# Flamingo block on one core: the first expert group in two parts, and the tail reordered with batch 0 ahead of batch 1

## The chip, the cores and the metric

The kernel runs on one core of a Trainium2 chip. The metric is the device time of one execution in microseconds. Before the change it is 463.04 us, the median of three runs (459.29, 463.04, 464.19). One execution was profiled; its own time is 460.48 us, with a span of 458.7 us in the trace.

## The reference

Four blocks in a row work on `x` of shape (2, 512, 128), each added with a tanh gate. `ctx` has shape (2, 77, 128).

```
x = x + tanh(g_xattn[0]) * perceiver_attention(ctx, layernorm(x), ...)    # 16 heads of 64, softmax over 589 keys
x = x + tanh(g_ffn[0])   * moe(layernorm(x), ...)                         # 64 experts, top 8, at most 64 tokens each
x = x + tanh(g_xattn[1]) * bidaf_attention(layernorm(x), ctx, ...)        # L1_xattn
x = x + tanh(g_ffn[1])   * task_mixed_ffn(layernorm(x), ...)              # L1_ffn

def L1_xattn(hc, hq):      # per batch
    Sim = (hc @ w1)[:, :, None] + (hq @ w2)[:, None, :] + einsum(hc * w3, hq) + b_sim
    hq_hat = softmax(Sim, axis=2) @ hq
    hc_bar = softmax(max(Sim, axis=2)) @ hc           # one row per batch
    return concat[hc, hq_hat, hc * hq_hat, hc * hc_bar] @ W_qv + b_qv

def L1_ffn(x):             # per batch
    g = mean_over_tokens(relu(x @ gate_w1.T + gate_b1) @ gate_w2.T + gate_b2)   # 8 numbers
    mW1 = W1 + sum_e g[e] * TW1[e];  mb1 = b1 + g @ Tb1
    mW2 = W2 + sum_e g[e] * TW2[e];  mb2 = b2 + g @ Tb2
    return gelu(x @ mW1.T + mb1) @ mW2.T + mb2
```

## The kernel before

There is one program, written by hand for each engine, with semaphores between them; an engine works strictly in the order in which its calls stand. The 1,024 tokens are 8 tiles of 128 rows, tiles 0 to 3 being batch 0 and 4 to 7 batch 1. `xs` holds the running sum.

The first block runs over 16 units of two heads and one batch (to about 298 us of the span). Then the router picks experts, and the mixture runs over 8 groups of 8 experts. For each group VectorE builds a table of which token goes to which slot (`build_take`), TensorE turns it into token numbers (`slot_tokens`, `slot_columns`), VectorE converts them (`save_tokens`), and GpSimd gathers the rows with four indirect DMAs (`gather`) into `xr`. TensorE transposes them (`turn_gathered`), ScalarE copies the result to `xg` (`save_gathered`), TensorE multiplies by the gate and up weights (eight experts, two passes each, inside `group`), ScalarE and VectorE make `hh` of it, TensorE multiplies by the down weights, and VectorE splits the result into `ehi` and `elo`, which `scatter` adds to the output with tables of where each slot goes (`even_give` on ScalarE in two activations, `odd_give` on VectorE). Group 2's token numbers come out of the body of group 0, group 3's out of group 1's.

The tail is everything behind the last scatter: `turn_out` and `add_experts` put the mixture into `xs`, then the third and the fourth block. Both first normalise `xs`: `measure_batch` on VectorE, `root_half` on ScalarE (square root, so another function table than the exponentials and the gelu), and then either `normalise_zero` (VectorE, batch 0) or `invert_second` with `normalise_second` (ScalarE, batch 1). `turn_batch` transposes a batch. In the third block `similarities`, `score`, `weigh`, `turn_weights` and `attend` are the attention, `turn_best`, `spread_best`, `batch_mean` and `fold_mean` make `hc_bar` and fold it into the weights `wc`, and `features` adds three products to a bank that `feature_bias` has begun with the bias (a product with one row of ones). In the fourth, `gate`, `rectify`, `gate_sums`, `gate_rows`, `blend_gates` and `mix_biases` make the eight gate numbers, `mix` multiplies the task weights by them (once for `mw1`, once for `mw2`, per batch), `up` and the gelus follow, and `down` gives the output tiles, four per batch. In the tail TensorE mixes the weights of both batches before it begins the output tiles of either. `keep_clock(n)` is a filler: n products of ones, two passes each, into a bank that nobody reads.

## Time and profile before

| | |
|---|---|
| time, median of 3 (lowest, highest) | 463.04 us (459.29, 464.19) |
| the profiled execution's own time | 460.48 us |
| its span in the trace | 458.7 us |
| busy, share of the span: TensorE, VectorE, ScalarE, GpSimd | 94%, 64%, 62%, 49% |
| mean granted clock of TensorE | 0.97 of full speed |
| chain that ended last: TensorE, VectorE, GpSimd | 79%, 9%, 3% |

A busy share is an average over stages. In the page, the chain is followed back from the last instruction to what released each step. A clock of 1.00 is 2.4 GHz and 0.50 is 1.2 GHz; a value between them is a mean over a window in which it changed. In a timeline, the bracket is the idle time of the engine before that instruction and what ended it. A float32 product is two passes, so the trace shows 16 for the eight experts of a group; a transpose is one pass.

### The profile page before, as it was taken

The page shows a single profiled execution, that of the slowest core. Times are in us where ns is not written, and L with a number is a line of the kernel's source. Part 1 is how long each engine was busy: PE and PEld are TensorE (multiplying, and loading weights), DVE is VectorE, ACT ScalarE, POOL GpSimd, SP SyncE. Part 2 cuts the span into 40 slices and gives each one's busy share as a digit, 9 for nine tenths or more (in the row PEclk, how much of TensorE's full clock was granted, in tenths as well). Part 3 has the DMA queues.
Part 4 walks back from the last instruction along what each step waited for, and adds up shares of the span by engine and source line. Part 5 has one row for each costly group of instructions (what it writes and reads, how often), then busy time and mean ns, then how long its engine had stood idle before and what let it go on. Part 6 is the DMA issues. An engine that isn't in the chain of part 4 may idle for free.

```text
span 458.7 us, 6938 instructions
## 1 busy us (share of the span) xinstructions
PE 431.6 (94%) x2516; PEld 289.4 (63%) x2516; DVE 295.7 (64%) x548; ACT 285.8 (62%) x510; POOL 225.5 (49%) x167
## 2 busy tenths in 40 slices
PE   8779999999999999999999999998589998999997
PEld 6546656665675775765676564585357776767546
DVE  6875765866766766676586577877587665564531
ACT  3655867867776776786786774232648877554341
POOL 7408449757757856856766676303457530000000
PEclk9968999999999999999999999999799999987999
DMA  7700001001011011001000101057568997700001
GB/s 218 192 1 18 2 0 40 3 25 41 0 31 41 3 30 40 9 23 42 30 3 23 31 1 30 0 124 166 150 194 227 261 272 169 143 1 1 0 1 46
DMA packets 21382, 30.21 MB, mean 66 GB/s; under 512 B 7523, under 2 KB 13925, under 8 KB 21349
## 3 DMA queue, kind: packets, MB, share of 16 engines
q1 hardware_dynamic: 19813, 26.63, 21.9%
q0 software_dynamic: 1536, 3.15, 3.0%
q8 instruction: 20, 0.33, 0.3%
q14 instruction: 13, 0.11, 0.1%
HBM read 28.28 MB, written 1.43 MB: 65 GB/s over the span
## 4 chain that ended last, share of the span: by engine, by line
PE 79%; DVE 9%; POOL 3%; issue 3%; ACT 3%; DMA 2%; DVEq 0%; POOLq 0%
PE psum L1450 15%; PE psum L1412 8%; PE psum L1438 8%; PE psum L1439 8%; PE psum L1656 5%; PE psum L1393 4%; PE psum L1464 3%; PE psum L1476 3%; POOL xr L557 3%; PE psum L1340 2%; PE psum L1798 2%; PE psum L1827 2%; PE psum L1713 2%; PE psum L1854 2%; PE psum L1844 2%
## 5 line engine op out<-in xcount | busy, mean ns | idle before, releaser
L610 ACT ACTIVATE pt<-psum 128x512 f32<-128x512 f32 (+1 forms) x160 | 93.4, 595 | 72.0 <-PE psum L1439 69.7
L943 DVE TENSOR_REDUCE nmax<-psum 128x1 f32<-128x592 f32 x128 | 96.1, 773 | 32.8 <-PE psum L1412 32.6
L519 POOL TENSOR_TENSOR psm<-psm,pt 128x1024 f32<-128x1024 f32 (+1 forms) x47 | 111.9, 2380 | 7.6 <-ACT pt L610 2.1
L1450 PE MATMUL psum<-pt,vv 128*64 128x512 f32 (+1 forms) x320 | 75.2, 598 | 0.0
L1412 PE MATMUL psum<-kk,qq 128*128 128x296 f32 x256 | 61.8, 323 | 6.9 <-ACT qq L638 4.3
L1438 PE MATMUL psum<-qq,kk 128*128 128x512 f32 (+1 forms) x160 | 66.4, 415 | 0.3 <-issue 0.3
L515 POOL TENSOR_TENSOR psm<-pt 128x1024 f32<-128x1024 f32 x16 | 38.0, 2375 | 58.4 <-ACT pt L610 58.4
L1439 PE MATMUL psum<-qlm,ko 68*128 68x512 f32 (+1 forms) x160 | 64.7, 404 | 0.0
L1412 PEld LDWEIGHTS psum<-kk,qq 128*128 128x128 f32 x256 | 45.1, 194 | 30.0 <-issue 16.9
L557 POOL DMA_INDIRECT xr<-rows,tok x32 | 35.2, 1100 | 26.7 <-DVE tok L1094 18.8
L1450 PEld LDWEIGHTS psum<-pt,vv 128*64 128x64 f32 (+1 forms) x320 | 21.4, 137 | 41.1 <-issue 36.7
L931 DVE TENSOR_TENSOR kk<-psum,kk 64x589 fp32r<-64x589 f32 x32 | 24.7, 770 | 32.6 <-ACT kk L616 32.1
L949 DVE TENSOR_TENSOR qlm<-psum,mask 4x512 fp32r<-4x512 f32 x32 | 21.8, 682 | 21.6 <-PE psum L1426 21.1
L1438 PEld LDWEIGHTS psum<-qq,kk 128*128 128x128 f32 (+1 forms) x160 | 29.6, 185 | 4.7 <-issue 2.0
L507 POOL TENSOR_TENSOR onorm<-osb,rsum 128x512 f32<-128x512 f32 x13 | 16.6, 1273 | 30.8 <-DMA rsum<-shares 30.8
L1439 PEld LDWEIGHTS psum<-qlm,ko 68*128 68x128 f32 (+1 forms) x160 | 29.5, 184 | 1.0 <-issue 0.2
L1340 PE MATMUL psum<-ones_f 128*128 128x128 f32 x196 | 28.6, 296 | 1.1 <-POOL ones_f L436 1.1
L1340 PEld LDWEIGHTS psum<-ones_f 128*128 128x128 f32 x196 | 26.8, 210 | 4.1 <-issue 2.8
L616 ACT ACTIVATE kk<-psum 64x589 fp32r<-64x589 f32 x32 | 21.1, 658 | 7.3 <-PE psum L1381 5.3
L755 ACT ACTIVATE gsq<-queue,minus_slot 128x1024 f32<-128x1024 uint8 x16 | 18.3, 1146 | 7.1 <-DMA queue<-places 3.6
L937 DVE TENSOR_TENSOR qlm<-psum,qq 64x512 fp32r<-64x512 f32 x32 | 22.0, 688 | 1.0
L1656 PE MATMUL psum<-give,ehi 128*128 128x512 f32 x56 | 18.9, 420 | 2.6 <-DVE elo L1144 2.6
(264 smaller groups left out, 739.7 us busy)
## 6 DMA issues: line engine op xcount, KB each, us to landing
wgu<-in_wgu_dram SPq DMA_DIRECT2D x8, 768.0 KB, 7.4
tw<-in_tw_dram SPq DMA_DIRECT2D x16, 256.0 KB, 6.9
queue<-places SPq DMA_DIRECT2D x16, 256.0 KB, 5.0
rsum<-shares SPq DMA_DIRECT2D x26, 128.0 KB, 3.0
wdn<-in_wdn_dram SPq DMA_DIRECT2D x8, 384.0 KB, 4.9
wx<-in_wqkv_dram SPq DMA_DIRECT2D x8, 192.0 KB, 3.1
xs<-in_x_dram SPq DMA_DIRECT2D x2, 256.0 KB, 3.3
...
```

The source lines that it names most:

```text
L515: pool.tensor_tensor(psm[b][:, :, :], pt[b][:, 0, :, :], pt[b][:, 1, :, :], ALU.add)\
L519: pool.tensor_tensor(psm[b][0:w, :, :], psm[b][0:w, :, :], pt[b][0:w, jt, :, :], ALU.add)\
L557: pool.indirect_dma_start(out=xr[g % 3][:, p, :], out_offset=None, in_=token_rows, in_offset=bass.IndirectOffsetOnAxis(ap=tok[g % 3][:, p: ...
L610: act.activation(pt[u % 2][0:w, jt, h, :], sbank[h][0:w, :], ACT.Exp, scale=SCALE)\
L931: dve.tensor_tensor(kk[b][DH:P, h, 0:KV], xb(c, 0)[DH * h:DH * (h + 1), 0:KV], kk[b][0:DH, h, 0:KV].bitcast(F32), ALU.subtract).then_inc(s ...
L943: dve.tensor_reduce(nmax[:, c % 2, r // TILES, r % TILES:r % TILES + 1], xb(c, j).rearrange("p (a n) -> p a n", a=2)[:, :, 0:KH], AX.XY, A ...
L1340: pe.matmul(bank(k)[:, 0:P], ones_f[:, :], ones_f[:, :], start=True, stop=True)
L1412: ins = pe.matmul(xb(c, j)[:, N * a:N * a + KH], qq[b][:, h, P * t:P * (t + 1)], kk[b][:, h, first_key:first_key + KH], start=True, stop=True)
L1438: pe.matmul(sbank[h][0:w, :], kk[b][:, h, P * jt:P * jt + w], qq[b][:, h, :], start=True, stop=False)
L1439: pe.matmul(sbank[h][0:w, :], ko[b][0:DH + TILES, h, P * jt:P * jt + w], qlm[b][0:DH + TILES, h, :], start=False, stop=True).then_inc(sem( ...
L1450: ins = pe.matmul(obank[DH * h:DH * (h + 1), :], vv[b][0:w, jt, DH * h:DH * (h + 1)], pt[b][0:w, jt, h, :], start=(jt == 0), stop=(jt == J ...
L1656: ins = pe.matmul(bank(k), part[:, p, :], give[p][:, 512 * k:512 * (k + 1)], start=False, stop=last and part is elo)
```

## The change

In the first expert group, the four gathers signal in two pairs. TensorE transposes the first pair, ScalarE copies that half, and TensorE multiplies four experts before it takes the second pair, with fillers between. ScalarE builds the second give table of the group after the copy for group 1, no longer before the copy for group 0.

In the tail, VectorE normalises both batches. The tables for exp, square root and gelu are loaded by one-column activations ahead of use. The bias of the features, and that of the output, come in by products with the identity instead of one row of ones (the rows of `b_qv_row` and `b2_row` in `small` are the same on all partitions). VectorE multiplies the attended context from PSUM, and ScalarE copies it afterwards. There are 35 filler calls in the tail instead of 17, at other places. Batch 0's context sum, gate, mixing, up and first two output tiles stand ahead of batch 1's mixing, and the waits of `up`, `down`, `out_bias` and the results are per batch.

```diff
+        def wait_gathered(eng, g):
+            if g == 0:
+                for h in range(2):
+                    eng.wait_ge(sem(f"first_gathered{h}"), 16 * PG // 2)
+            else:
+                eng.wait_ge(sem(f"gathered{g % 3}"), 16 * PG * (g // 3 + (1 if g % 3 else 0)))
...
+                        .then_inc(sem(f"gathered{g % 3}" if g else f"first_gathered{p // 2}"), 16)
...
             save_idx(0)
             save_idx(1)
+            act.wait_ge(sem("half_turned"), 1)
+            act.activation(xg[:, 0:N // 2], bank(4)[:, 0:N // 2], ACT.Copy).then_inc(sem("half_saved"), 1)
             even_give(0, 0)
-            even_give(0, 1)
-            save_gathered(0)
+            act.wait_ge(sem("x_turned"), 1)
+            act.activation(xg[:, N // 2:N], bank(7)[:, 0:N // 2], ACT.Copy).then_inc(sem("xg_ready"), 1)
...
                     save_gathered(g + 1)
+                if first:
+                    even_give(0, 1)
...
             def save_attended(b):
-                act.wait_ge(sem("hqh_full"), b + 1)
+                act.wait_ge(sem("f3_ready"), b + 1)
                 act.activation(hqh[:, N * b:N * (b + 1)], bank(2 + b), ACT.Copy).then_inc(sem("hqh_ready"), 1)
...
             root_half(2, 0)
             act.wait_ge(sem("hcT_full"), 1)
             act.activation(hcT[:, 0:N], bank(0), ACT.Copy).then_inc(sem("hcT_ready"), 1)
             root_half(2, 1)
-            normalise_second(2, "hc_ready")
+            act.activation(table_warm[:, :], eps_t[:, :], ACT.Exp)
+            act.wait_ge(sem("hcT_full"), 2)
+            act.activation(hcT[:, N:2 * N], bank(1), ACT.Copy).then_inc(sem("hcT_ready"), 1)
             weigh(0)
             weigh_batch(0)
             save_turned(0)
             weigh(1)
             save_attended(0)
             weigh_batch(1)
+            act.activation(table_warm[:, :], eps_t[:, :], ACT.Sqrt)
             save_turned(1)
             root_half(3, 0)
+            save_normed(0)
             save_attended(1)
-            save_normed(0)
             rectify(0)
             root_half(3, 1)
-            normalise_second(3, "z_ready")
+            act.activation(table_warm[:, :], eps_t[:, :], ACT.Gelu_apprx_tanh)
             save_normed(1)
+            activate(0)
             rectify(1)
...
+            activate(1)
...
-            def normalise_zero(n, ready):
-                dve.wait_ge(sem("std"), 2 * n - 1)
-                dve.wait_ge(sem("var"), 2 * n - 1)
-                vo.mark(dve.reciprocal(rstd[:, 0:TILES], std[:, 0:TILES]))
+            def normalise_batch(b, n, ready):
+                dve.wait_ge(sem("std"), 2 * n - 1 + b)
+                dve.wait_ge(sem("var"), 2 * n - 1 + b)
+                vo.mark(dve.reciprocal(rstd[:, TILES * b:TILES * (b + 1)], std[:, TILES * b:TILES * (b + 1)]))
                 vo.settle()
...
             def multiply(b):
-                dve.wait_ge(sem("hqh_ready"), b + 1)
-                dve.tensor_tensor(f3[:, N * b:N * (b + 1)], hcT[:, N * b:N * (b + 1)], hqh[:, N * b:N * (b + 1)], ALU.mult)\
+                dve.wait_ge(sem("hqh_full"), b + 1)
+                dve.wait_ge(sem("hcT_ready"), b + 1)
+                dve.tensor_tensor(f3[:, N * b:N * (b + 1)], bank(2 + b), hcT[:, N * b:N * (b + 1)], ALU.mult)\
                     .then_inc(sem("f3_ready"), 1)
...
             add_experts(0)
             measure_batch(0)
             add_experts(1)
-            normalise_zero(2, "hc_ready")
+            normalise_batch(0, 2, "hc_ready")
             measure_batch(1)
-            invert_second(2)
+            normalise_batch(1, 2, "hc_ready")
             score(0)
             find_best(0)
-            dve.wait_ge(sem("hcT_full"), 2)
-            dve.tensor_copy(hcT[:, N:2 * N], bank(1)).then_inc(sem("hcT_ready"), 1)
             save_best(0)
+            normalise_weights(0)
             save_spread(0)
-            normalise_weights(0)
             score(1)
             find_best(1)
             fold_mean(0)
             save_best(1)
             multiply(0)
+            normalise_weights(1)
             save_spread(1)
-            normalise_weights(1)
             add_context(0)
-            measure_batch(0, lambda: fold_mean(1))
+            measure_batch(0)
+            normalise_batch(0, 3, "z_ready")
             multiply(1)
-            normalise_zero(3, "z_ready")
+            fold_mean(1)
+            blend_gates(0)
+            mix_biases(0)
             add_context(1)
             measure_batch(1)
-            blend_gates(0)
-            invert_second(3)
-            mix_biases(0)
             dve.wait_ge(sem("weights_loaded"), 16 * 9)
             add_up(0)
+            normalise_batch(1, 3, "z_ready")
+            add_bias(0)
+            add_down(0)
             blend_gates(1)
             mix_biases(1)
-            add_down(0)
+            finish(0)
             add_up(1)
...
+            add_bias(1)
             add_down(1)
...
+            for k in range(1, T // 2):
+                finish(k)
...
+            keep_clock(5, 5)
+
+            def raise_tokens(g, experts):
+                for e in experts:
+                    a = 256 * (e // 2)
+                    ins = pe.matmul(bank(5, 2)[64 * (e % 2):64 * (e % 2) + 64, a:a + 2 * FF], xg[:, CAP * e:CAP * (e + 1)],
+                                    wgu[g % 2][:, PG * (e % 2) + e // 2, :], start=True, stop=True)
+                return ins
+
+            for h in range(2):
+                pe.wait_ge(sem(f"first_gathered{h}"), 16 * PG // 2)
+                for p in range(PG // 2):
+                    ins = pe.transpose(bank(7 if h else 4)[:, P * p:P * (p + 1)], xr[0][:, PG // 2 * h + p, 0:D], ident[:, :])
+                ins.then_inc(sem("x_turned" if h else "half_turned"), 1)
+                keep_clock(3, 3)
+                if h == 0:
+                    pe.wait_ge(sem("half_saved"), 1)
+                    pe.wait_ge(sem("wgu_loaded0"), 16)
+                    pe.wait_ge(sem("tok_ready"), 2)
+                    raise_tokens(0, range(EG // 2))
+                    keep_clock(3, 3)
 
...
+                raise_tokens(g, range(EG // 2 if first else 0, EG)).then_inc(sem("gu_full"), 1)
...
+            def feature_bias(b, k):
+                pe.matmul(bank(b)[:, N // 2 * k:N // 2 * (k + 1)], ident[:, :],
+                          small_at("b_qv_row").unsqueeze(1).broadcast_to([P, TILES // 2, D]), start=(k == 0), stop=False)
...
+                pe.wait_ge(sem("g_ready"), 2 * (b + 1))
+                pe.matmul(bank(7)[:, D:2 * D], ident[:, :], small_at("b2_row"), start=True, stop=False)
...
                 for c in range(FC):
                     if b:
                         pe.wait_ge(sem("u_ready"), c + 1)
-                    elif c == FC - 1:
-                        pe.wait_ge(sem("hsum_ready"), B)
+                        if 2 + c == 4:
+                            pe.wait_ge(sem("out_ready"), 1)
+                    elif c == 1:
+                        pe.wait_ge(sem("zT_ready"), B)
                     pe.matmul(bank(2 + c), mw1[b][:, P * c:P * (c + 1)], hcT[:, N * b:N * (b + 1)], start=True, stop=True)\
...
-            def down(b):
+            def down(t):
+                b, k = t // TILES, t // 2
                 pe.wait_ge(sem("u_ready"), FC * (b + 1))
...
+                pe.wait_ge(sem("mw2_ready"), b + 1)
+                for c in range(FC):
+                    ins = pe.matmul(quarter(k)[:, D * (t % 2):D * (t % 2 + 1)], uT[b][:, c, P * (t % TILES):P * (t % TILES + 1)],
+                                    mw2[b][:, c, :], start=(c == 0), stop=(c == FC - 1))
+                if t % 2:
+                    ins.then_inc(sem("ffn_full"), 1)
...
             keep_clock(2)
             turn_out(1)
-            keep_clock(8)
+            keep_clock(14)
             turn_batch(0, 0, "hc_ready", "hcT_full")
-            keep_clock(3)
+            keep_clock(4, 6)
             similarities(0)
-            feature_bias(0)
             turn_batch(1, 1, "hc_ready", "hcT_full")
+            feature_bias(0, 0)
+            keep_clock(4, 6)
             turn_best(0)
             similarities(1)
             spread_best(0)
-            feature_bias(1)
+            feature_bias(0, 1)
+            keep_clock(1, 6)
             turn_weights(0)
+            keep_clock(2, 6)
             batch_mean(0)
+            turn_best(1)
             attend(0)
-            turn_best(1)
+            spread_best(1)
             features(0, hcT, wc[:, 0, :], "wc_ready")
-            features(0, hqh, wqv[:, 1, :], "hqh_ready")
-            spread_best(1)
-            features(0, f3, wqv[:, 2, :], "f3_ready", last=True)
+            keep_clock(1, 6)
+            features(0, f3, wqv[:, 2, :], "f3_ready")
+            feature_bias(1, 0)
+            features(0, hqh, wqv[:, 1, :], "hqh_ready", last=True)
             turn_weights(1)
+            feature_bias(1, 1)
             batch_mean(1)
             attend(1)
-            features(1, hcT, wc[:, 1, :], "wc_ready")
-            features(1, hqh, wqv[:, 1, :], "hqh_ready")
+            keep_clock(4, 6)
             turn_batch(0, 2, "z_ready", "zT_full")
-            features(1, f3, wqv[:, 2, :], "f3_ready", last=True)
+            keep_clock(3, 6)
             gate(0)
-            keep_clock(4, 6)
+            features(1, f3, wqv[:, 2, :], "f3_ready")
+            pe.wait_ge(sem("wc_ready"), B)
             gate_sums(0)
             gate_rows(0)
+            features(1, hcT, wc[:, 1, :], "wc_ready")
+            features(1, hqh, wqv[:, 1, :], "hqh_ready", last=True)
             pe.wait_ge(sem("tw_loaded"), 16 * TWL)
             pe.wait_ge(sem("blend_ready"), 1)
             mix(tw1, 0, 0, "mw1_full")
+            out_bias(0)
+            pe.wait_ge(sem("context_added"), B)
+            mix(tw2, 0, 1, "mw2_full")
             turn_batch(1, 3, "z_ready", "zT_full")
-            mix(tw2, 0, 1, "mw2_full")
+            up(0)
             gate(1)
-            up(0)
+            down(0)
+            pe.wait_ge(sem("bias_added"), 1)
             gate_sums(1)
             gate_rows(1)
+            down(1)
             pe.wait_ge(sem("blend_ready"), 2)
+            pe.wait_ge(sem("mw1_ready"), 1)
             mix(tw1, 1, 0, "mw1_full")
-            out_bias(0)
             out_bias(1)
             pe.wait_ge(sem("mw2_ready"), 1)
             mix(tw2, 1, 1, "mw2_full")
             up(1)
-            for b in range(B):
-                down(b)
+            for t in range(2, T):
+                if t == 2 * 3:
+                    pe.wait_ge(sem("bias_added"), B)
+                down(t)
```

TensorE in the first group, before (`xr` gathered rows, `take` slot tables, L1340 the filler):

```order
L1340 MATMUL psum<-ones_f 128x128 x6
L1648 MATMUL psum<-ident,xr 128x128 [waits gathered0]
L1648 MATMUL psum<-ident,xr 128x128 x3
L1683 MATMUL psum<-wgu,xg 64x192 [waits tok_ready,wgu_loaded0,xg_ready]
L1683 MATMUL psum<-wgu,xg 64x192 x7
L1633 MATMUL psum<-take,tokid 32x512 [waits take_ready]
L1633 MATMUL psum<-take,tokid 32x512 x3
L1633 MATMUL psum<-take,tokid 32x512 [waits take_ready]
```

and changed:

```order
L1689 MATMUL psum<-ident,xr 128x128 [waits first_gathered0]
L1689 MATMUL psum<-ident,xr 128x128
L1346 MATMUL psum<-ones_f 128x128 x3
L1682 MATMUL psum<-wgu,xg 64x192 [waits tok_ready,wgu_loaded0,half_saved]
L1682 MATMUL psum<-wgu,xg 64x192 x3
L1346 MATMUL psum<-ones_f 128x128 x3
L1689 MATMUL psum<-ident,xr 128x128 [waits first_gathered1]
L1689 MATMUL psum<-ident,xr 128x128
L1346 MATMUL psum<-ones_f 128x128 x3
L1682 MATMUL psum<-wgu,xg 64x192 [waits wgu_loaded0,xg_ready]
L1682 MATMUL psum<-wgu,xg 64x192 x3
L1639 MATMUL psum<-take,tokid 32x512 [waits take_ready]
```

The eight experts stand in two fours now, each behind its own two transposes, and nine filler calls stand among them.

ScalarE at the same place, before (`gsq`, `give` are one give table):

```order
L730 ACTIVATE idxs<-psum 128x2x4x64 [waits idx_full] x2
L755 ACTIVATE gsq<-queue,minus_slot 128x1024 [waits queue_loaded0]
L758 ACTIVATE give<-gsq,ones_f 128x1024 [waits gsq_ready]
L755 ACTIVATE gsq<-queue,minus_slot 128x1024 [waits give_even_ready,queue_loaded0]
L758 ACTIVATE give<-gsq,ones_f 128x1024 [waits gsq_ready]
L736 ACTIVATE xg<-psum 128x512 [waits x_turned]
L770 ACTIVATE th<-psum 128x384 [waits gu_full]
```

and changed:

```order
L736 ACTIVATE idxs<-psum 128x2x4x64 [waits idx_full] x2
L770 ACTIVATE xg<-psum 128x256 [waits half_turned]
L761 ACTIVATE gsq<-queue,minus_slot 128x1024 [waits queue_loaded0]
L764 ACTIVATE give<-gsq,ones_f 128x1024 [waits gsq_ready]
L773 ACTIVATE xg<-psum 128x256 [waits x_turned]
L778 ACTIVATE th<-psum 128x384 [waits gu_full]
```

The two copies of `xg` halves stand around the first give table, and the second table has gone behind the first tanh.

TensorE in the tail from batch 0's last features to the first mixing, before (L1340 the filler, `aw` weights, `e` and `ya` the batch mean, `gw` the gate, `tw` the task weights):

```order
L1748 MATMUL psum<-ident,ya 128x128 [waits z_ready] x4
L1798 MATMUL psum<-wqv,f 128x128 [waits f3_ready]
L1798 MATMUL psum<-wqv,f 128x128 x3
L1805 MATMUL psum<-hcT,gw 128x512 [waits zT_ready]
L1340 MATMUL psum<-ones_f 128x128 x4
L1814 MATMUL psum<-hsum,gw2x 128x1 [waits hsum_ready]
L1814 MATMUL psum<-hsum,gw2x 128x1
L1820 MATMUL psum<-hsum,gw 8x1
L1821 MATMUL psum<-gw,hsum 128x8
L1827 MATMUL psum<-tw,blend 32x512 [waits blend_ready,tw_loaded]
L1827 MATMUL psum<-tw,blend 32x512 x7
```

and changed, from batch 0's turn on:

```order
L1767 MATMUL psum<-ident,ya 128x128 [waits z_ready] x4
L1346 MATMUL psum<-ones_f 128x128 x3
L1824 MATMUL psum<-hcT,gw 128x512 [waits zT_ready]
L1817 MATMUL psum<-wqv,f 128x128 [waits f3_ready]
L1817 MATMUL psum<-wqv,f 128x128 x3
L1833 MATMUL psum<-hsum,gw2x 128x1 [waits hsum_ready,wc_ready]
L1833 MATMUL psum<-hsum,gw2x 128x1
L1839 MATMUL psum<-hsum,gw 8x1
L1840 MATMUL psum<-gw,hsum 128x8
L1817 MATMUL psum<-wc,hcT 128x128 [waits wc_ready]
L1817 MATMUL psum<-wc,hcT 128x128 x3
L1817 MATMUL psum<-wqv,hqh 128x128 [waits hqh_ready]
```

Batch 0 is turned and gated before two of the three feature products of batch 1, which now stand behind the gate's sums and right ahead of the mixing.

## Rows read from the trace of the kernel before

**Rows 1.** The page, its first line.

```profile
span 458.7 us, 6938 instructions
```

**Rows 2.** Windows, first group: window, length, five engines' busy us (instructions), clock, DMA share, GB/s.

```profile
324.00:326.00 2.00, 1.12 (x4) 0.72 (x4) 1.52 (x2) 1.97 (x3) 1.70 (x2) 0.50 0.32 91
...
330.00:332.00 2.00, 0.84 (x12) 0.62 (x8) 1.97 (x4) 1.30 (x4) 0.00 (x0) 0.82 0.89 292
```

**Rows 3.** The same view, in the tail.

```profile
406.00:408.00 2.00, 1.33 (x9) 0.75 (x8) 1.40 (x5) 1.97 (x4) 0.00 (x0) 1.00 0.00 0
408.00:410.00 2.00, 2.00 (x12) 1.19 (x11) 0.76 (x4) 1.72 (x10) 0.00 (x0) 0.81 0.00 0
410.00:412.00 2.00, 2.00 (x8) 1.24 (x7) 1.30 (x5) 0.07 (x1) 0.00 (x0) 0.50 0.01 4
...
418.00:420.00 2.00, 2.00 (x12) 1.76 (x10) 0.22 (x2) 0.03 (x1) 0.00 (x0) 0.63 0.00 0
```

**Rows 4.** Timeline of VectorE, first group: start us, us, engine, line, operation, tiles, shapes, idle before.

```profile
324.48 2.36 DVE L1085 TENSOR_TENSOR take<-valb,slotsx 128x2048 bf16<-128x2048 bf16 x2 [2.03 <-DMA xr<-rows,tok]
329.71 0.56 DVE L1122 SCALAR_TENSOR_TENSOR hh<-th,psum 128x384 f32<-128x384 f32 x1 [2.87 <-ACT th L770]
...
333.05 0.15 DVE L1094 CAST tok<-psum 128x4 int32<-128x4 f32 x1
```

**Rows 5.** Timeline of TensorE, first two groups.

```profile
324.50 1.12 PE L1648 MATMUL psum<-ident,xr 128*128 128x128 f32 x4 [2.87 <-DMA xr<-rows,tok]
326.32 2.83 PE L1683 MATMUL psum<-wgu,xg 128*64 128x192 f32 x16 [0.70 <-ACT xg L736]
...
334.61 1.52 PE L1683 MATMUL psum<-wgu,xg 128*64 128x192 f32 x16 [0.69 <-ACT xg L736]
```

**Rows 6.** Timeline of ScalarE, first group.

```profile
324.63 1.15 ACT L758 ACTIVATE give<-gsq,ones_f 128x1024 fp32r<-128x1024 f32 x1
325.69 0.58 ACT L736 ACTIVATE xg<-psum 128x512 f32<-128x512 f32 x1
```

**Rows 7.** Timeline of GpSimd, second gather; and the gathers' times to landing.

```profile
318.23 0.95 POOL L557 DMA_INDIRECT xr<-rows,tok  x1 [0.30 <-issue]
...
DMA to landing us min/median/max: 2.6/5.0/6.7
```

**Rows 8.** Chain of waits: start us, us, what.

```profile
337.70 5.02 DMA xr<-rows,tok
```

**Rows 9.** Timeline of TensorE in the tail.

```profile
400.50 1.95 PE L1340 MATMUL psum<-ones_f 128*128 128x128 f32 x16
...
405.04 1.12 PE L1759 MATMUL psum<-small,ones_f 1*128 1x512 f32 x2
...
413.68 2.06 PE L1792 MATMUL psum<-aT,cs 77*128 77x512 f32 x2
...
421.25 1.03 PE L1779 MATMUL psum<-e,ya 128*128 128x1 f32 x8
422.14 1.11 PE L1792 MATMUL psum<-aT,cs 77*128 77x512 f32 x2
...
424.33 1.16 PE L1798 MATMUL psum<-wqv,hqh 128*128 128x128 f32 x8
...
430.60 1.92 PE L1827 MATMUL psum<-tw,blend 128*32 128x512 f32 x16 [0.24 <-DVE blend L1258]
```

**Rows 10.** Timeline of ScalarE, the square root's table and what follows.

```profile
399.97 1.28 ACT L702 ACT_TABLE_LOAD   x1
401.26 0.30 ACT L702 ACTIVATE std<-mv,eps_t 128x4 f32<-128x4 f32 x1
```

**Rows 11.** Timeline of VectorE in the tail.

```profile
401.81 1.12 DVE L1186 TENSOR_SCALAR ya<-xs,mv,rstd 128x128 f32<-128x128 f32 x4
...
420.87 0.75 DVE L1166 SCALAR_TENSOR_TENSOR xs<-psum,tg,xs 128x512 f32<-128x512 f32 x1 [0.33 <-PE psum L1798]
...
456.05 0.48 DVE L1328 SCALAR_TENSOR_TENSOR res<-psum,tg,xs 128x256 f32<-128x256 f32 x1 [1.30 <-PE psum L1854]
```

128 lines of the change are left out of this document (44 added, 84 removed).

## The prediction

> **What bounds the kernel now.** I read the page first, then the granted clock in short windows, then the chain of waits, then the timelines of TensorE, VectorE, ScalarE and GpSimd around the first expert group and over the tail. The span is 458.7 us [rows 1], and its chain runs mostly through TensorE, so what counts is where TensorE waits and at what clock it runs. The reader should see two stretches at 1.2 GHz instead of 2.4. The first lies in the first expert group: the granted clock is 0.50 at 324 to 326 us and 0.82 on average at 330 to 332 [rows 2], after TensorE had waited 2.87 us for gathered rows [rows 5]. The second lies in the tail: 0.81 at 408 to 410, then 0.50, and 0.63 at 418 to 420 [rows 3]. Read as parts of two-microsecond windows, these shares put the tail's fall at 408.8 to 419.5, 10.7 us, and the end of the first at about 330.7.
>
> The first group's chain goes over VectorE. The gathered rows land at 324.46. VectorE then builds a take table (2.36 us), waits 2.87 us for the gate's tanh, computes hh, builds another table and converts the tokens of group 2 at 333.05 [rows 4]. Only then can GpSimd gather group 2, whose last transfer lands at 342.72 and releases TensorE [rows 8]. The gate was late because four transposes and sixteen expert passes ran at half clock (1.12 and 2.83 us; the next group's sixteen take 1.52 [rows 5]), and because ScalarE, in a give table, copied xg only at 325.69, 1.2 us after the landing [rows 6].
>
> **Part 1, the first group in halves.** The first two gathers get a semaphore of their own. The second is issued at 318.23 and done at 319.18; a gather lands 2.6 to 6.7 us after that, 5.0 in the median [rows 7]. The fourth of the same four took 2.6 (321.90 to 324.46), so I put the second at 322.0; at the latest it lands just ahead of the fourth, at 324.2. With 322.0: two transposes, the half copy on ScalarE to 322.7, four experts (0.76 us, half of 1.52), a give table of 2.3 us on ScalarE to 325.1. The second half lands at 324.46 as before, its copy ends at 325.45, four experts at 326.25, the tanh (0.5) at 326.8. VectorE is free at 326.84, when its table ends. From there hh (1.1), table (2.35) and tokens (0.15) end at 330.4, against 333.2: **2.8 us** earlier. More isn't there, as the table behind the landing is the next bound. At half clock the experts end 0.75 later and 2.0 remain; with the landing at 324.2 the give table pushes the second copy to 327.3, and 0.8 remain.
>
> The second give table, moved behind the copy of group 1's xg, runs from 331.3 to 333.6 and holds group 1's tanh to 334.1. VectorE is in its table for group 4 until 334.6 and hides that; were it not, it would cost up to 0.75. GpSimd is free at 327.8, so the gathers of group 2 move with their tokens. SyncE's queue load for group 2 waits for the moved give table, and the next expert load stands behind it: both come about 2.7 us later relative to the gather. The transfers share the DMA engines, so the landing (9.5 us after the tokens) could come 1.5 nearer, where TensorE is ready for it (338.0), or 1 further off. I take it unchanged, because the same bytes move. Groups 2 to 7 pass the 2.8 on; bounds 0 to 4.3.
>
> **Part 2, the tail up to batch 0's context sum.** Times on the old axis. Six more filler calls, each two passes, stand before batch 0's turn. Sixteen passes go from 400.50 to 402.29, 0.112 each [rows 9]; twelve more cost 1.35, of which 0.45 lies beside the wait for VectorE's tiles: the turn ends at 404.2, 0.9 later. Batch 1 is normalised by VectorE (four tiles, 1.12 us [rows 11]) and no longer by ScalarE. ScalarE copies batch 0 before it takes batch 1's root, so that comes at 405.15 and the tiles end at 406.55. VectorE scores batch 0 only after them: its maxima are ready at 407.6, 1.4 us later than now. In exchange the exp table loads beside this, and the four exps end at 409.1, as now.
>
> From 407.0 the chain is TensorE's order. At full clock: a half bias 0.5 (of 1.12), fillers 0.9, similarities 1.1, half bias 0.5, filler 0.22, weights turned 0.5, fillers 0.45, mean 1.05, attend 0.95 (1.11 with overlap), three feature sets 3.0 (1.16 each), filler 0.22, half bias 0.5 [rows 9], and four single products of about 0.25: 10.9 us, less 0.3 of overlap at the seams, gives 417.6. The context sum of batch 0 starts at 420.87 now [rows 11]: **3.2 us**. Nearly all of it is the clock: attend takes 2.06 in the low stretch and 1.11 outside [rows 9]. The eighteen added filler calls are 4.0 us of TensorE time in all, and stand in the sum wherever they delay something. The identity products use 128 rows for one; a pass of 512 columns takes 0.55 with 1 row [rows 9] and 0.5 with 77 or 128, so the swap costs nothing (bounds 0 and 0.2).
>
> **Part 3, batch 0 ahead.** Sum, statistics, root and tiles of batch 0 take 3.9 us to 421.5; TensorE covers them with weights, bias, mean, attend and four fillers, 3.9 too. Turn, three fillers over the copy, gate 0.9, features 1.0, gate sums 0.9 and two feature sets 2.0 end at 427.2, where mixing starts; now it starts at 430.60 [rows 9]. So **3.4 us**, part 2's included. From there to the last result, at 456.05 now [rows 11], both orders hold the same products, and I count no difference. The new waits there are met, if narrowly: the gelus of batch 0 end when its first output may begin, its gate's sums have that output as cover, up of batch 1 needs one result in SBUF, ready four microseconds before. If those were late by one ScalarE pass each, it would cost 1.5; if the old order's waits on the gate's blend have gone, it gives 0.5.
>
> ScalarE's table load shows 1.28 us with the next activation 1.29 after its start [rows 10], and the sum uses that. The Trainium skill, "ScalarE: Activation LUTs", section "What ACT_TABLE_LOAD costs", gives about 2.66 us for a switch, its drain included. By that the gelu load ahead of the copy of z would end 1.4 later and hold the up products 0.35, the exp load 0.15: 0.5 us less gain. The row speaks against it, as nothing stands between load and activation.
>
> **Sum.** 2.8 + 3.4 = 6.2 us off the profiled execution's 460.48: 454.3. The median before, 463.04, is 2.6 above that execution (runs 459.29 to 464.19); from it, 456.8. I give the middle, **455.5 us**. One per cent is 4.6 us, about what a measurement can tell from no change.
>
> **Rivals.**
> A, the clock falls in the tail all the same (0.16). For it: at 406 to 408 TensorE was busy 1.33 of 2 us and the clock fell right after [rows 3], so no long gap is needed. Against: the new order leaves fewer waits there. From 408.8 the order is dense, and 10.7 us at half clock do 5.35 us of it; the context sum comes at 422.9, 5.3 later than forecast. Gain 0.9: 459.6 (462.1 from the median).
> B, group 2's gathers land no earlier, because the loads are in their way (0.14). For it: 5.02 us from the last issue to the landing [rows 8], twice the quickest. Against: those loads come later now, not earlier. The tail's 3.4 remain: 457.1 (459.6).
> C, slower (0.07): the low clock outlives the fillers in the middle of the tail, where gates, one-column products and waits stand. TensorE is the bound there, so a microsecond at half clock costs 0.5: 12.4 us of it cancel the gain, 21.6 make it slower by over 1%, and low from 420 to the end, 32 us, it costs 16 and gives 470. Rows show 10.7 at most, and never below 0.50 [rows 2, 3]. The Trainium skill, "TensorE: Matmul & The Clock Gate", section "Seeing it yourself", tells of trn2 traces stuck at a lower ratio for over 50 us; no row here does.
> D, group 2's gathers land 1.5 us sooner after their tokens (0.03): gain 7.7, 452.8.
> The forecast has 0.60.
>
> **Numbers.** The range holds the forecast with its bounds, B, D and the nearer half of A: 450.5 to 461.0. Faster by over 1%: 0.55 of the forecast's 0.60, 0.07 of B's 0.14, and D's 0.03: 0.65. Within 1%: the rest of these and A: 0.28. Slower: 0.07.
>
> **What would show it.** Group 2's tokens 2.8 us sooner after the first landing; granted clock 1.00 from 322 to the end; batch 0's context sum some 3 us nearer to the scatter's end; and the mixing 3.4 nearer. It is wrong if a window behind the scatter shows a low clock, if group 2's transposes are released as late after the first landing as now, or if the up and output products of the new order wait for ScalarE or VectorE.

## The result

The changed kernel takes **459.75 us** in the median of 12 runs (457.02 to 462.28), the kernel before 462.5 us (458.34 to 464.72). The ratio is **0.9941** (95% interval 0.9914 to 0.9969): faster by 2.75 us, clear of noise and inside the 1% that the forecast called no change. The forecast was 455.5. The profiled execution takes 459.74 us, with a span of 457.9.

Three stretches answer the rows of before. First the granted clock: windows of two microseconds, with the engines' busy time, and `PEclk` as the third value from the end.

```profile
core 0: us, PE busy (x) PEld busy (x) DVE busy (x) ACT busy (x) POOL busy (x), PEclk, DMA share, GB/s
322.00:324.00 2.00, 0.51 (x3) 0.51 (x4) 0.08 (x1) 0.00 (x0) 1.65 (x2) 0.81 0.46 123
324.00:326.00 2.00, 2.00 (x11) 1.69 (x12) 2.00 (x2) 1.75 (x3) 1.71 (x1) 0.50 0.22 59
326.00:328.00 2.00, 2.00 (x16) 1.45 (x14) 0.28 (x1) 0.83 (x2) 0.95 (x1) 0.84 0.21 56
...
332.00:334.00 2.00, 1.50 (x18) 1.32 (x19) 1.75 (x4) 0.45 (x1) 0.26 (x1) 0.87 0.44 184
334.00:336.00 2.00, 1.31 (x8) 0.77 (x8) 1.93 (x4) 1.29 (x2) 1.63 (x2) 0.50 0.52 171
340.00:342.00 2.00, 2.00 (x9) 1.60 (x8) 2.00 (x2) 1.20 (x2) 0.00 (x0) 0.92 0.97 231
...
408.00:410.00 2.00, 2.00 (x16) 1.71 (x15) 1.74 (x6) 1.72 (x6) 0.00 (x0) 1.00 0.00 0
```

The low stretch of the tail [rows 3] is gone. The one of the first group still stands, but is half as long: about 323.2 to 326.7, where before had 323.9 to 330.7. And a **new** one lies in group 1, from about 333.5 to 340.3, where before had 1.00. It lies in no forecast and no rival.

TensorE in the first group, against [rows 5] (L1689 turns a pair of gathered rows, L1346 is the filler, L1682 the expert passes):

```profile
start us, us, engine line op out<-in xcount [idle before <-releaser]
323.49 0.69 PE L1689 MATMUL psum<-ident,xr 128*128 128x128 f32 x2 [2.72 <-DMA xr<-rows,tok]
323.97 1.49 PE L1346 MATMUL psum<-ones_f 128*128 128x128 f32 x6
325.39 1.47 PE L1682 MATMUL psum<-wgu,xg 128*64 128x192 f32 x8
326.79 0.94 PE L1346 MATMUL psum<-ones_f 128*128 128x128 f32 x6
327.56 0.38 PE L1689 MATMUL psum<-ident,xr 128*128 128x128 f32 x2
327.78 0.83 PE L1346 MATMUL psum<-ones_f 128*128 128x128 f32 x6
328.54 0.87 PE L1682 MATMUL psum<-wgu,xg 128*64 128x192 f32 x8
```

VectorE there, against [rows 4]:

```profile
323.92 2.36 DVE L1093 TENSOR_TENSOR take<-valb,slotsx 128x2048 bf16<-128x2048 bf16 x2 [2.04 <-DMA xr<-rows,tok]
329.98 0.55 DVE L1130 SCALAR_TENSOR_TENSOR hh<-th,psum 128x384 f32<-128x384 f32 x1 [3.70 <-ACT th L778]
...
333.31 0.16 DVE L1102 CAST tok<-psum 128x4 int32<-128x4 f32 x1
```

The first pair of rows is there at 323.49, and VectorE is released by the last pair at 323.92: the two halves land 0.43 us apart. Yet the second pair is turned only at 327.56, as it stands in TensorE's order behind the first experts and two sets of fillers. VectorE waits 3.70 us for the tanh instead of 2.87, and group 2's tokens come 9.39 us after the landing; before, 8.57.

In the tail I measure from the end of the last scatter pass (399.32 before, 401.41 after):

| from the last scatter's end to | before | after | difference | forecast |
|---|---|---|---|---|
| batch 0's context sum starts (419.20) | 21.55 | 17.79 | -3.76 | -3.2 |
| mixing starts (428.96) | 31.28 | 27.55 | -3.73 | -3.4 |
| last result ends (455.63) | 57.21 | 54.22 | -2.99 | -3.4 |

The two profiled executions add up so, each part after less before: start to landing -0.56 (the same code but for one filler call), landing to group 2's tokens **+0.82**, from there to the last scatter **+1.83**, the tail **-2.99**: 0.90 us earlier. Of the +1.83, 1.06 lies in front of group 2's transposes: before, they started 9.71 us after the tokens' cast, having waited 1.53 us for the rows; now they start 10.77 us after it (344.08) without such a wait, behind TensorE's own slow work in group 1. The medians are 2.75 apart, more than that. The profiled execution of before, with a mean granted clock of 0.970, was one of its better ones: of the 27 executions of it beside the first four experiments, 25 had a lower mean, mostly 0.963 to 0.967, and those at 0.963 averaged 463.3 us. Of the changed kernel's 12, nine had 0.978, the profiled one among them. So the two profiled executions compare a good one of before with an ordinary one of the changed kernel.

### The profile page after: what moved, and what is told of

Same layout as the page of the kernel before. It is cut to its first block, busy times and chain, and to the rows that moved or that the text cites. A ratio compares the mean times of both kernels' runs of the same rounds, so it can differ in the third digit from the quotient of the medians.

```text
span 457.9 us, 7070 instructions
## 1 busy us (share of the span) xinstructions
PE 433.5 (95%) x2572; PEld 293.8 (64%) x2572; DVE 297.2 (65%) x553; ACT 283.9 (62%) x506; POOL 225.9 (49%) x167
## 4 chain that ended last, share of the span: by engine, by line
PE 77%; DVE 9%; issue 5%; POOL 4%; ACT 3%; DMA 2%; DVEq 0%; POOLq 0%
PE psum L1456 15%; PE psum L1418 8%; PE psum L1444 8%; PE psum L1445 8%; PE psum L1662 4%; PE psum L1399 4%; POOL xr L563 4%; PE psum L1470 3%; PE psum L1346 3%; PE psum L1482 3%; PE psum L1873 2%; PE psum L1846 2%; PE psum L1865 2%; PE psum L1372 1%; PE psum L1732 1%
## 5 line engine op out<-in xcount | busy, mean ns | idle before, releaser
L1346 PE MATMUL psum<-ones_f 128*128 128x128 f32 x248 | 36.2, 293 | 1.1 <-POOL ones_f L442 1.1
L1346 PEld LDWEIGHTS psum<-ones_f 128*128 128x128 f32 x248 | 33.8, 208 | 4.6 <-issue 3.2
L1399 PEld LDWEIGHTS psum<-wx,kvT 128*128 128x128 f32 (+1 forms) x160 | 20.1, 187 | 2.0 <-DVE nmax L951 0.4
```

The source lines that it names most:

```text
L1346: pe.matmul(bank(k)[:, 0:P], ones_f[:, :], ones_f[:, :], start=True, stop=True)
L1399: ins = pe.matmul(xb(c, STEP_V)[0:w, P * jt:P * (jt + 1)], kvT[c % 2][:, P * jt:P * jt + w], wx[c // 2 % 2][:, 2 * P:3 * P], start=True, s ...
```

## The experiments

Two measures serve throughout, from each kernel's profiled execution: **T**, from the release of VectorE's take table by the gathered rows to the start of the cast that writes group 2's tokens, and **S**, from the end of the last scatter pass to the end of the last result. S proved very steady for a given tail; T and the groups are not. T, S and the last column come from one execution each, the medians from 4 to 12. The kernels were timed in batches on different chips, each batch with the kernel before beside it (medians 462.1, 463.2, 463.2 and 461.9 us), so across batches the ratios are what compares. "Low" lists where the granted clock was under 1.00 behind 300 us and ahead of the last result.

| kernel | median us | ratio to before (95%) | T | S | low |
|---|---|---|---|---|---|
| before | 462.5 | 1 | 8.57 | 57.2 | 323-331, 409-420 |
| changed | 459.75 | 0.9941 (0.9914-0.9969) | 9.39 | 54.2 | 323-327, 333-341 |
| tail_only | 460.71 | 0.9967 (0.9946-0.9988) | 8.47 | 54.2 | 325-329, 332-340 |
| first_only | 462.74 | 1.0008 (0.9980-1.0037) | 8.81 | 57.2 | 317-325, 409-421 |
| pairs_together | 460.43 | 0.9961 (0.9933-0.9989) | 9.70 | 54.2 | 324-328, 344-352 |
| tail_warm_wait | 456.62 | 0.9896 (0.9861-0.9932) | 6.78 | 54.2 | none |
| halves_warm_wait | 459.57 | 0.9939 (0.9912-0.9967) | 8.27 | 54.2 | 334-338 |
| halves_copied_first | 458.79 | 0.9916 (0.9889-0.9942) | 6.78 | 52.6 | 329-340 |
| first_rows_alone | 459.94 | 0.9953 (0.9914-0.9993) | 7.65 | 54.2 | 324-342 |
| warm_wait_only | 460.95 | 0.9965 (0.9936-0.9994) | 7.15 | 57.2 | 330-337, 408-419 |
| old_order_new_fill | 458.73 | 0.9910 (0.9879-0.9942) | 7.22 | 54.1 | none |
| new_order_old_fill | 456.92 | 0.9877 (0.9839-0.9915) | 8.62 | 52.6 | 318-322, 331-339 |
| one_row_bias | 462.74 | 0.9984 (0.9945-1.0022) | 6.78 | 59.3 | 334-338, 409-424 |
| identity_old_order | 459.23 | 0.9968 (0.9933-1.0003) | 7.07 | 53.0 | 342-347 |
| changed_fewer_fills | 458.75 | 0.9932 (0.9904-0.9961) | 7.87 | 52.6 | 342-347 |
| trimmed_tail | 457.03 | 0.9876 (0.9833-0.9920) | 8.82 | 54.0 | 318-322, 420-424 |
| **filled_groups** | **455.62** | **0.9862 (0.9817-0.9907)** | 6.78 | 52.6 | none |

### Which part does what

**tail_only**: the changed kernel with the first group whole.

```diff
-            act.wait_ge(sem("half_turned"), 1)
-            act.activation(xg[:, 0:N // 2], bank(4)[:, 0:N // 2], ACT.Copy).then_inc(sem("half_saved"), 1)
...
+            even_give(0, 1)
+            save_gathered(0)
...
-            for h in range(2):
-                pe.wait_ge(sem(f"first_gathered{h}"), 16 * PG // 2)
...
+            turn_gathered(0)
```

> The changed kernel with the first expert group whole again, as before the change; the tail keeps every part of the change. Theory: the halves cost about 2.7 us up to the last scatter, because their rows land together and the clock falls a second time in group 1, and the new tail gives 3.0. Then this kernel lies 2 to 3 us under the changed one, at some 457 us and 0.988 of the kernel before, with the last scatter back at about 399 us and no low clock at 333 to 340. Rival: the two halves are worth nothing either way and the later last scatter of the one profiled execution is chance; then this kernel runs as the changed one, 0.994.

**first_only**: the reverse, the halves on the kernel before.

> The kernel before with the first expert group in halves and nothing else. Theory: slower than the kernel before by 2 to 2.7 us (1.004 to 1.006), with the second fall of the granted clock at about 333 us. Rival one, the halves are neutral: 1.000. Rival two, my forecast of this part was right and its gain is lost elsewhere: 0.994.

With the group whole the kernel isn't faster than the changed one (460.71 to 459.75), and the halves alone aren't slower than before (1.0008). So my first theory, that the halves cost 2.7 us, fell: they are worth nothing that can be measured either way. The second fall of the clock is not theirs, since tail_only has it too, at 332 to 340, and first_only has none there. Nor can it be the tail's: up to the last scatter tail_only makes the same calls as the kernel before, whose profiled execution had no such fall. So the +1.83 us is not shown to be the change's doing; it may be the difference between two executions. What the halves don't do is give 2.8 us.

The tail's 3.0 us of S is not all seen in the timed runs either: tail_only is 0.33% faster, 0.54% at most by its interval, and 3.0 us would be 0.65%. What took the rest back isn't known.

**pairs_together**: the second pair turned right behind the first, fillers behind both.

> The changed kernel with the second pair of rows turned right behind the first pair, its six filler calls together behind them, and only then the first four experts. Theory A: as both pairs land within half a microsecond, the order was what held the second pair (turned at 327.56 though landed by 323.9); the second copy then stands ready at 327 and the last four experts follow directly, so the gate is full some 1.0 us sooner than in the changed kernel, and the whole is 1 us shorter. Theory B: ScalarE's give table, until 326.8, and the half clock are what counts, and the gain is under 0.3 us. Either way the first group's landing stays.

Neither better nor worse (T 9.70, ratio 0.9961): the order of the two turns decided nothing. The second copy was ready at 326.9, about when theory A had it, but the six filler calls behind the turns, at half clock, ran from 324.41 to 327.18, and the first four experts started only at 327.10. The outcome is theory B's, with the fillers holding the experts beside the give table.

### When the rows land

**first_rows_alone**: the first gather has its own semaphore. This kernel also turns all four tiles at once, copies both halves ahead of the give table and has no fillers among them, which the lines here don't show.

```diff
-.then_inc(sem(f"gathered{g % 3}" if g else f"first_gathered{p // 2}"), 16)
+.then_inc(sem(f"gathered{g % 3}" if g else f"first_gathered{min(p, 1)}"), 16)
```

> The changed kernel with the first gather on a semaphore of its own and the other three together, all four turned at once, both copies ahead of the give table, no fillers among them. The gathers are issued one behind the other, about 1.4 us apart, so the first is issued some 4 us ahead of the last. Theory now: they land together all the same; TensorE's first transpose is released at most 1 us ahead of the full landing on VectorE. My forecast's assumption (each lands 2.6 to 5 us behind its issue): the first transpose is released about 320.5 to 322, 2 us or more ahead.

GpSimd's four issues and TensorE's two releases, in this kernel's timelines:

```profile
317.04 1.17 POOL L563 DMA_INDIRECT xr<-rows,tok  x1 [5.90 <-DVE tok L1102]
318.51 0.95 POOL L563 DMA_INDIRECT xr<-rows,tok  x1 [0.30 <-issue]
319.76 0.95 POOL L563 DMA_INDIRECT xr<-rows,tok  x1 [0.30 <-issue]
321.01 1.35 POOL L563 DMA_INDIRECT xr<-rows,tok  x1 [0.30 <-issue]
```

```profile
322.61 0.33 PE L1689 MATMUL psum<-ident,xr 128*128 128x128 f32 x1 [0.92 <-DMA xr<-rows,tok]
324.72 0.90 PE L1689 MATMUL psum<-ident,xr 128*128 128x128 f32 x3 [1.78 <-DMA xr<-rows,tok]
```

The first gather's issue ends 4.15 us ahead of the last one's (318.21 and 322.36), but its rows are there only 2.1 us ahead (322.61 and 324.72). The truth lies between my two theories: it took 4.4 us after the end of its issue, the last one 2.4. So the releases come closer together than the issues do. The pairs came 0.43 us apart in the changed kernel. In halves_copied_first the turns start 1.16 us apart, but there the first one was held by the fillers, so its rows had landed earlier by an unknown amount. The Trainium skill, "DMA: Bandwidth & Descriptors", section "Anatomy of one DMA — SWDGE (gpsimd) path", gives a transfer of this path a fixed cost of about 2.0 us and little more for so few bytes. The last of the four agrees with 2.4; the first, at 4.4, does not. What delays it wasn't isolated. T is 7.65 here, with the clock low from 324 on; the whole group at low clock had 8.57 and 8.47 (before, tail_only). So with the copies ahead of the give table some 0.8 us was gained behind the landing, but no timed run shows it (0.9953), and whether the halves or the place of the give table gave it wasn't separated.

### The filled wait

**tail_warm_wait**: `keep_clock(6, 5)` becomes `keep_clock(20, 5)` ahead of the first gathered rows, in tail_only. **warm_wait_only**: the same on the kernel before. **halves_warm_wait**: `keep_clock(5, 5)` to 19 in the changed kernel.

> Tail of the change, first group whole, with 14 more filler calls (28 passes of 0.112, 3.1 us) ahead of the first gathered rows, over the wait of 2.87 us in which the clock fell before. Theory: the granted clock then stays 1.00 at 324 to 331; transposes and sixteen expert passes take 0.56 and 1.5 us in place of 1.12 and 2.83, so the gate's tanh and hh come about 1.9 us sooner, and the kernel is 1.5 to 2 us faster than with the tail alone. Rival: the clock falls all the same or falls later in group 1, and nothing is gained (within 0.5 us of the tail alone); or the gathers land later than the fillers' end and a short wait is left.

> The kernel before with 14 more filler calls ahead of the first gathered rows and nothing else. Theory: the filled wait is worth the same with the old tail as with the new (3.3 us between tail_only and tail_warm_wait): 458.8 us, 0.993. The tail's low stretch at 409 to 419 stays. Rival: the filled wait only moves the fall into group 1 or 2, and the gain is under 1 us, 461.5.

> The changed kernel, first group in halves, with 14 more filler calls ahead of the first gathered rows, as in tail_warm_wait (456.62 us, 0.9896), which has the group whole. With the clock at 1.00 in both, the two differ in the halves alone. My forecast's term: the halves end the tokens of group 2 about 2.8 us sooner, 453.8 us. Theory now: both pairs of rows land within about half a microsecond, and the second pair stands behind the give table and the fillers, so the halves give 0 to 0.8: 455.8 to 457.5. Rival: they cost up to 1.5 us, as the second pair is turned late: 458.

In the kernel with the new tail and the whole group, this wait was worth more than the halves. With it filled, TensorE in tail_warm_wait:

```profile
320.33 4.63 PE L1338 MATMUL psum<-ones_f 128*128 128x128 f32 x40
325.52 0.66 PE L1646 MATMUL psum<-ident,xr 128*128 128x128 f32 x4 [0.55 <-DMA xr<-rows,tok]
326.86 1.52 PE L1674 MATMUL psum<-wgu,xg 128*64 128x192 f32 x16 [0.69 <-ACT xg L738]
```

The transposes take 0.66 for 1.12 and the passes 1.52 for 2.83 [rows 5], T falls from 8.47 to 6.78, and no low stretch follows in this execution, though the rows came at 325.5, later than in any kernel so far. The time falls by 4.1 us (the ratio by 0.7%), above the expected 2; the profiled execution has no fall in group 1 either. On the old kernel it is worth less (0.35%), as group 1's fall came all the same in the profiled execution (330 to 337), and in the changed kernel nothing (0.9939 for 0.9941). The fill does not hold the clock every time: of the eight kernels with this wait filled and no further fillers in the groups, six show a low stretch between 329 and 347. In new_order_old_fill the clock fell already at 318, ahead of the fillers; they then ran until 326.2, two microseconds past the landing, and T is 8.62.

With this wait filled, the halves in the form of the change cost about 1 us of T: 8.27 (7.87 in changed_fewer_fills, whose clock also stayed at 1.00 there), against 6.78 to 7.22 in the six kernels with the group whole and no low clock around the landing. The times agree in direction (ratios 0.9939 and 0.9896), but their intervals overlap. ScalarE shows why:

```profile
324.97 0.39 ACT L770 ACTIVATE xg<-psum 128x256 f32<-128x256 f32 x1 [7.36 <-PE psum L1689]
325.25 1.14 ACT L761 ACTIVATE gsq<-queue,minus_slot 128x1024 f32<-128x1024 uint8 x1
326.43 1.15 ACT L764 ACTIVATE give<-gsq,ones_f 128x1024 fp32r<-128x1024 f32 x1
327.53 0.39 ACT L773 ACTIVATE xg<-psum 128x256 f32<-128x256 f32 x1
```

The second copy waits for its give table and for TensorE, whose second turn starts at 327.11 for rows released at 324.59.

**halves_copied_first**: both pairs turned at once, both copies ahead of the give table, no fillers among the halves (tail as in new_order_old_fill).

> The tail of new_order_old_fill and the filled wait, with the first group in halves in its best order: both pairs turned at once behind their landings, no fillers among them, and ScalarE copies both halves ahead of its give table. Measured so far, from VectorE's release by the landing to group 2's tokens: group whole 6.78 us (tail_warm_wait), halves 8.27 (halves_warm_wait). Theory: the give table between the two copies was what the halves cost; this kernel comes to 6.1 to 6.8, so the halves gain 0 to 0.7 against the whole group, and the time is that of new_order_old_fill within 1 us. My forecast's term would be 5.9 and 2.8 us less time, which needs the first pair 2.5 us ahead of the second. Rival: the halves still cost over 1 us.

T is 6.78, that of the whole group in tail_warm_wait. But the equality hides a gain and a loss:

```profile
325.00 1.52 PE L1682 MATMUL psum<-wgu,xg 128*64 128x192 f32 x16
326.56 1.15 ACT L764 ACTIVATE give<-gsq,ones_f 128x1024 fp32r<-128x1024 f32 x1
327.62 0.47 ACT L778 ACTIVATE th<-psum 128x384 f32<-128x384 f32 x1
328.12 0.55 DVE L1130 SCALAR_TENSOR_TENSOR hh<-th,psum 128x384 f32<-128x384 f32 x1 [1.09 <-ACT th L778]
```

The experts end at 326.52, 1.85 us after the landing; in tail_warm_wait they end 2.88 after it (328.38 and 325.50). Yet the tanh starts only at 327.62, when ScalarE's give table ends, and VectorE waits 1.09 us for it. With the give table behind the tanh, hh could start when VectorE's table ends, at 327.03: an estimate from these rows is 1.1 us less of T, if what waits for the give table can bear it. That order was not tried. The time stays above new_order_old_fill (458.79 to 456.92, intervals overlapping); this profiled execution has a low stretch at 329 to 340. Whether the halves bring that on, or chance does, stays open.

### What holds the clock in the tail

**new_order_old_fill**: tail_warm_wait without the eighteen filler calls that the change adds to the tail. **old_order_new_fill**: warm_wait_only with fourteen of them and one shifted into the old order, one-row products kept. The edit shown is the first one's, against the changed kernel's tail, in part.

```diff
-            keep_clock(14)
+            keep_clock(8)
             turn_batch(0, 0, "hc_ready", "hcT_full")
-            keep_clock(4, 6)
+            keep_clock(3)
...
-            keep_clock(4, 6)
             turn_best(0)
...
```

> tail_warm_wait with the tail's filler calls of before (2, 8, 3 and one set of 4): the eighteen that the change adds are out, order, identity products and VectorE's normalising stay. Theory: the fillers hold the clock; without them it falls near 409 again for some 10 us, and the time goes up by 3 to 4 us to about 460. Rival: order and 128-row products keep TensorE busy enough; the clock stays and the time falls by what the fillers took on the path, 0 to 1.5 us, to about 455.5 to 456.6.

> warm_wait_only with fourteen of the change's eighteen added filler calls and one more shifted into the old tail, at the same points: order, one-row bias products and ScalarE's normalising as before. Theory: if nearly all that the tail gains is clock, this kernel comes within 1 us of tail_warm_wait, at 456.6 to 457.6 us. Rival: the order is what gains; then the fillers cost what they give back and it runs as warm_wait_only, at about 459.

Both hold the clock at 1.00 in the tail of their profiled execution. In the new order the eighteen aren't needed there: S falls from 54.2 to **52.6** without them, so 1.6 us of the fillers stand on the path. The timed runs can't show so little (0.9877 and 0.9896). In the old order the fifteen give in S what the change's whole tail gives: 54.1 from 57.2 (ratios 0.9910 and 0.9965, whose intervals just overlap).

**one_row_bias**: new_order_old_fill with the biases from one row again.

```diff
-                pe.matmul(bank(b)[:, N // 2 * k:N // 2 * (k + 1)], ident[:, :],
-                          small_at("b_qv_row").unsqueeze(1).broadcast_to([P, TILES // 2, D]), start=(k == 0), stop=False)
+                pe.matmul(bank(b)[:, N // 2 * k:N // 2 * (k + 1)], ones_f[0:1, :],
+                          small_at("b_qv_row", 1).unsqueeze(1).broadcast_to([1, TILES // 2, D]), start=(k == 0), stop=False)
```

> new_order_old_fill (456.92 us, scatter's end to last result 52.6 us, clock 1.00 in its tail) with the bias products of the tail from one row of ones again in place of the 128-row identity. Theory one: the 128-row products are what keeps the clock up without the fillers; with one row the clock falls near 409 again for about 10 us, and the stretch from the scatter's end grows by 3 to 5 us. Theory two: the order is (fewer waits, the attends and features earlier); then the stretch stays within 0.3 us of 52.6.

**identity_old_order**: warm_wait_only with identity products and nothing else of the change.

> warm_wait_only (460.95 us; scatter's end to last result 57.2 us, granted clock low at 408 to 419) with the bias products of the tail against the 128-row identity; order, fillers and ScalarE's normalising as before the change. Theory one: these products alone hold the clock, as taking them out of the new order lost it (one_row_bias, 59.3 us); then the stretch is 52 to 54 us and the time some 457. Theory two: the order is needed as well, since the old one idles 0.7 us ahead of batch 1's similarities; then the clock falls as in warm_wait_only and nothing changes (57.2, 461).

This is the largest surprise of the study. One row costs the new order 6.6 us (S 59.3), and the timed runs say so too (0.9984 against 0.9877, intervals apart). 128 rows give the old order 4.2 in the profiled execution (S 53.0 for 57.2), more than the change's whole tail. [rows 3] has the window 406 to 408 of the kernel before; this is identity_old_order, whose tail has the same instructions in the same order but for the operands of the bias products:

```profile
406.00:408.00 2.00, 1.27 (x8) 0.71 (x7) 1.25 (x4) 1.97 (x5) 0.00 (x0) 1.00 0.00 0
408.00:410.00 2.00, 2.00 (x12) 1.16 (x10) 0.90 (x4) 1.58 (x10) 0.00 (x0) 1.00 0.00 0
```

then one_row_bias:

```profile
404.00:406.00 2.00, 1.98 (x14) 1.42 (x13) 1.57 (x10) 1.77 (x3) 0.00 (x0) 1.00 0.00 0
406.00:408.00 2.00, 1.61 (x10) 0.97 (x10) 1.53 (x6) 1.72 (x8) 0.00 (x0) 1.00 0.00 0
408.00:410.00 2.00, 2.00 (x14) 1.57 (x13) 1.48 (x6) 0.95 (x6) 0.00 (x0) 0.84 0.00 0
412.00:414.00 2.00, 2.00 (x6) 0.90 (x6) 0.86 (x4) 0.60 (x4) 0.00 (x0) 0.50 0.00 0
```

From 406 to 408 TensorE is busy 1.27 of 2 us in the kernel that keeps its clock, 1.33 in the one before and 1.61 in one_row_bias, which both lose it. In these executions time busy alone doesn't tell them apart; the rows of the bias products do. The Trainium skill, "TensorE: Matmul & The Clock Gate", section "What's actually happening", says that the gate goes by how busy the engine has been recently. That agrees with the filled wait (passes in 1.52 us for 2.83), but not with these three windows, where the kernel least busy is the one that keeps its clock.

For the old order the timed runs show no gain: 0.9968 against warm_wait_only's 0.9965. Of identity_old_order's 12 runs eight had a mean clock of 0.977 or more, against three of warm_wait_only's. Three others had 0.967 to 0.970 and one 0.933, and these four took 461 to 462.5 us. So the identity alone is shown to go with a held clock in one profiled execution, and doesn't seem to hold it in every one.

**changed_fewer_fills**: the changed kernel itself without its eighteen fillers in the tail.

> The changed kernel without the eighteen filler calls that it adds to the tail, all else as changed (first group in halves, its wait not filled). Theory: the identity products hold the clock without them, and the fillers cost 1.6 us on the path, as between tail_warm_wait (54.2 us from the scatter's end) and new_order_old_fill (52.6): the stretch comes to 52.6 and the time to about 458.2. Rival: with the cold first group the clock falls in the tail in some executions, and the time is that of the changed kernel or longer, 460 to 462.

S is 52.64, as expected, but the ratios (0.9932, and 0.9941 for the changed kernel) can't tell the two apart.

### A faster version

**filled_groups**: new_order_old_fill with fillers in the waits of groups 0 and 1. **trimmed_tail**: that, with seven fillers fewer in the tail.

```diff
+                if first:
+                    keep_clock(5, 3)
                 pe.wait_ge(sem("h_ready"), g + 1)
...
+                    if g == 1:
+                        keep_clock(4, 4)
                     if not last:
                         turn_gathered(g + 1)
...
+                if first:
+                    keep_clock(2, 3)
                 pe.wait_ge(sem("hT_ready"), g + 1)
...
                     turn_gathered(1)
+                    keep_clock(3, 3)
```

> new_order_old_fill with 14 more filler calls in the waits of the first two groups: five ahead of group 0's hidden values, two ahead of its hT, three behind group 1's transposes, four ahead of group 2's gathered rows. Theory: the second fall of the clock, in group 1, goes; runs show a mean granted clock of 0.988 to 0.992 in place of 0.981, and the time falls by 1.5 to 2.5 us to about 455. Rival: the fall only moves to a later group or into the wait for the gathered rows, and fillers that outlast their waits cost up to 1 us: 457 to 458.

> filled_groups with seven of the remaining filler calls of the tail out (8 to 6 and 3 to 1 ahead of batch 0's turn and similarities, 4 to 1 ahead of its second turn). Theory: they lie partly on the path, and the stretch from scatter to last result falls from 52.6 by 0.3 to 0.9 us. Rival: one of them holds the clock, and a low stretch in the tail costs 2 to 5 us.

filled_groups has no low stretch behind 300 us in its profiled execution and takes 455.62 us, 1.4% under the kernel before, with an interval (0.9817 to 0.9907) wholly below the changed kernel's (0.9914 to 0.9969). Against new_order_old_fill (0.9877) the gain itself is inside the noise. Its mean clocks are 0.981 to 0.989, not the 0.988 to 0.992 expected, so a fall still comes in some executions. trimmed_tail went too far in S, though its ratio (0.9876) is not apart from the others': its clock falls at 420, behind the second turn of batch 0 where four filler calls had become one, and S is 54.0.

```profile
418.07 0.39 PE L1338 MATMUL psum<-ones_f 128*128 128x128 f32 x2
418.48 1.10 PE L1757 MATMUL psum<-ident,ya 128*128 128x128 f32 x4
420.27 1.85 PE L1814 MATMUL psum<-hcT,gw 128*128 128x512 f32 x2 [0.69 <-ACT hcT L815]
```

## Why the prediction was wrong

- **The bound.** The reading held: two stretches at 1.2 GHz, the chain over VectorE's tables, the landing as the start of it. One size was misread: 0.81 at 408 to 410 puts the tail's fall at 409.2, not 408.8, so it lasts 10.2 us, not 10.7, and rival A's 5.35 would be 5.1.
- **Part 1, the second gather's landing at 322.0: this step failed.** I took 2.6 us from the end of its issue to its landing, as I read it for the fourth, though [rows 7] has 5.0 for the median. In the changed kernel the second issue ended at 318.54 and the pair released TensorE at 323.49, up to 4.95 us later and 0.43 ahead of the rest. My late bound (324.2) was the right neighbourhood and even had the second copy at 327.3 (it came at 327.98), but I still gave it 0.8 us of gain. It had no room for TensorE's own order: two sets of three filler calls and four experts, at half clock, stand before the second turn, and my sum held neither set. The term of -2.8 measured +0.82 in the profiled executions, and nothing in the timed runs (first_only 1.0008). I also called the table behind the landing the next bound; in halves_copied_first, with the clock at 1.00, it was ScalarE's give table ahead of the tanh.
- **"Groups 2 to 7 pass the 2.8 on."** Not tested as such, as there was nothing to pass. The loss of 1.83 us behind group 2's tokens goes with a second fall of the clock, in group 1, which I had not considered: I forecast 1.00 from 322 on. The edit isn't shown to cause it. The wait ahead of the first fall was hardly shortened (2.72 us for 2.87) and not filled. Filling it and doing nothing else to the group gave 0.7% with the new tail, 0.35% with the old, and nothing with the halves.
- **Part 2, the context sum 3.2 sooner.** 3.76; right, and the clock as its source too. But the step "the swap costs nothing" took the identity products for a neutral change, and rival A set its hope on the new order's fewer waits. The new order with one row lost the clock all the same (59.3). Products and order together hold it without the added fillers (52.6), and those cost 1.6 of S. The products alone gave 4.2 in one execution of the old order, and nothing in its timed runs.
- **Part 3.** The mixing came 3.73 sooner for 3.4. "No difference" from there on was off by 0.74: out_bias stands twice on its own, with a seam each (0.83 and 0.83 us, from 430.81 and 443.30 to the passes behind them), where one block of 1.08 stood before. That is 0.58; the remaining 0.16 I did not assign.
- **The table load.** The trace had 1.28 us with the next activation 1.29 after its start. The changed tail shows the same (407.15 to 408.45, 431.49 to 432.79), so the extra 0.5 us of the page's figure didn't arise.
- **Rivals.** A (a fall in the tail) and C didn't occur in the changed kernel. B had group 2's gathers no earlier, for the wrong reason: its price (457.1) came from loads in their way, while the tokens themselves weren't earlier. The one that happened, pairs that land together plus a second fall in group 1, was missing.
- **The sum.** -6.2 was forecast; the profiled executions differ by -0.90 at the last result, the medians by -2.75. The tail gave its part in the trace (2.99 of 3.4; alone, in timed runs, 0.33%); the first group gave none.
